# A graph network on one core: edges scattered and counted in two parts of 429 and 377 columns

**Trace summary.** How to read it: one execution, slowest core, us unless ns; L and a number is a source line. 1 busy time by engine, 2 the same in 40 slices (tenths; PEclk the granted TensorE clock), 3 DMA queues, 4 the chain that set the end, 5 groups by cost and what they waited for, 6 DMA issues and landing times. The chain is left out here.

```text
span 7084.0 us, 136739 instructions
## 1 busy us (share of the span) xinstructions
PE 5028.7 (71%) x29725; PEld 3356.8 (47%) x29725; DVE 4578.9 (65%) x11217; ACT 3196.1 (45%) x9222; POOL 3278.3 (46%) x3737
## 2 busy tenths in 40 slices
PE   8500002777323787888997999996999996999995
PEld 4200000322223233334445777774777775777774
DVE  9600001999899998942005777775877775777776
ACT  0000001555432886820004666664666664666664
POOL 1777775111110000000005777775777775777773
PEclk9655556999777998999998999998999998999997
DMA  0010000111686221255765887776777776787775
GB/s 18 16 26 2 2 2 23 72 75 70 226 287 215 76 69 52 68 195 212 276 249 138 192 190 186 185 186 138 190 191 183 187 186 146 192 189 186 184 186 123
DMA packets 933921, 989.66 MB, mean 140 GB/s; under 512 B 134280, under 2 KB 808197, under 8 KB 917536
## 3 DMA queue, kind: packets, MB, share of 16 engines
q1 hardware_dynamic: 805268, 701.32, 34.7%
q0 software_dynamic: 127664, 286.49, 16.7%
q10 hardware_dynamic: 864, 0.40, 0.0%
HBM read 680.67 MB, written 414.38 MB: 155 GB/s over the span
## 5 line engine op out<-in xcount | busy, mean ns | idle before, releaser
L1817 POOL DMA_INDIRECT hop_tail_rows<-nodes,hop_tail_at x2496 | 2362.5, 947 | 2391.5 <-DVE hop_tail_at L1967 1668.3
L1923 ACT ACTIVATE hop_ex<-hop_ps_logit,hop_neg_max 128x128 f32<-128x128 f32 x2496 | 882.8, 366 | 689.4 <-DVE hop_neg_max L1995 674.0
L2025 DVE SCALAR_TENSOR_TENSOR hop_state<-hop_state,hop_scale,hop_ps_sum 128x128 f32<-128x128 f32 x2496 | 862.0, 345 | 67.5 <-PE hop_ps_sum L1866 1.1
L1866 PEld LDWEIGHTS hop_ps_sum<-hop_rt,hop_exT 128*128 128x128 f32 x4992 | 652.5, 192 | 325.8 <-issue 195.0
L930 POOL DMA_INDIRECT slots<-edges_rec,edges_pos_i x689 | 666.5, 967 | 212.5 <-issue 209.5
L1880 PE MATMUL hop_ps_logit<-hop_right,hop_left 128*128 128x128 f32 x4992 | 723.7, 288 | 0.0
L1859 PE MATMUL hop_ps_right<-hop_rtT,graph_kw 128*128 128x512 f32 x1248 | 698.3, 642 | 1.0 <-ACT hop_rtT L1910 1.0
L1246 PE MATMUL asum_ps<-asum_e_all,asum_lhs 128*99 128x416 f32 (+3 forms) x1600 | 574.8, 502 | 153.6 <-DVE asum_e_all L1209 153.6
L1880 PEld LDWEIGHTS hop_ps_logit<-hop_right,hop_left 128*128 128x128 f32 x4992 | 604.7, 191 | 141.7 <-issue 141.7
L1866 PE MATMUL hop_ps_sum<-hop_rt,hop_exT 128*128 128x128 f32 x4992 | 665.7, 276 | 6.2 <-ACT hop_exT L1915 6.1
L2006 DVE TENSOR_TENSOR hop_rt<-hop_tail_rows,hop_ps_rel 128x512 f32<-128x512 f32 x624 | 429.0, 688 | 310.9 <-DMA hop_tail_rows<-nodes,hop_tail_at 272.7
(11 more groups left out here) (453 smaller groups left out, 9304.2 us busy)
## 6 DMA issues: line engine op xcount, KB each, us to landing
state<-hop_state SPq DMA_DIRECT2D x624, 258.0 KB
hop_left<-left SPq DMA_DIRECT2D x2496, 64.0 KB
cum<-count_cum POOLq DMA_DIRECT2D x368, 391.0 KB
layers_cnt<-cnt SPq DMA_DIRECT2D x75, 1562.5 KB, 6.9
hop_kinds<-type_rows SPq DMA_DIRECT2D x207, 384.0 KB
cntT<-split_cntT POOLq DMA_DIRECT2D x25, 1600.0 KB, 9.3
hop_tail_rows<-nodes,hop_tail_at POOLq DMA_INDIRECT x2496
split_cum<-cum SPq DMA_DIRECT2D x25, 1564.0 KB
```

What stands on the lines that cost most here:

```text
L1817: pool.indirect_dma_start(tail_rows[b][:, j, :], None, table_rows, bass.IndirectOffsetOnAxis(ap=tail_at[b][:, j:j + 1], axis=0)).then_inc( ...
L1866: mm = nc.tensor.matmul(ps_sum[s.slot(SUMS)][:, u * D:(u + 1) * D], exT[s.slot(2)][:, j * P:(j + 1) * P], rt[s.slot(6)][:, j, :], start=(j ...
L1923: act_ex = nc.scalar.activation(ex[s.slot(2)][:, at], ps_logit[s.slot(2)][:, at], ACT.Exp, bias=neg_max[s.slot(2)][:, u:u + 1], accum_out= ...
L2025: nc.vector.scalar_tensor_tensor(state[b][:, u, 0:D], was, scale[n][:, u:u + 1], ps_sum[s.slot(SUMS)][:, u * D:(u + 1) * D], ALU.mult, ALU ...
```

**Timings so far.**

| what | value |
|---|---|
| time, median of 3 | 7075.78 us |
| profiled execution, its time / its span | 7086.7 us / 7084.0 us |
| first and last indirect DMA of the scatter begin | 143.8 us, 1175.1 us |
| first and last copy of a running total begin | 1213.3 us, 1811.6 us |
| first load in the split; mean of each of its two subtractions of a window | 1829.9 us; 0.97 us and 2.60 us |
| DVE busy from 500 to 1100 us | 0 |
| granted TensorE clock, mean of the span | 0.881 |

**Task.**

```python
# 3125 nodes of 128 features, 103125 edges (src, dst, type)
xt = (x @ W.T + bias).reshape(n, 4, 32)
alpha = leaky_relu(alpha_src[src] + alpha_dst[dst], 0.2)
ex = exp(alpha - segment_max(alpha, dst)[dst])
out = segment_sum(xt[src] * (ex / (segment_sum(ex, dst)[dst] + 1e-16)), dst)
x = layernorm(x + out)
...  # a mean layer, three sum layers, then three hops over typed edges
```

**Change tried.** The edge columns are cut into parts of 429 and 377 columns. The first part is scattered in `sort_edges` (12 rounds) and `scatter_and_project` (21 rounds), and its records carry a flag bit (4096). `count_pairs` runs twice. Its first call reads the slots, counts the first part and stores running totals into a first tensor by SyncE, while GpSimd scatters the second part; GpSimd begins that once the slots have been read. The second call reads the slots again, counts the second part into a second tensor and writes the tables as before. A group has two chunks, not three, and the calls have 368 and 344 groups. In the split SyncE loads from the first tensor, and GpSimd then adds the second tensor's values onto the same tile by an accumulating DMA.

```diff
-EARLY = 9
+EARLY = 12
-JC = 3
-NR = 4
+JC = 2
+NR = 2
+PARTS = (33 * SCAT_COLS, EC - 33 * SCAT_COLS)
+NGS = [((EP * n + (2 * P - 2) * NB) // P + (JC - 1) * NB) // JC + 1 for n in PARTS]
+NGS = [-(-n // CUMS) * CUMS for n in NGS]
+NIS = [n * JC for n in NGS]
+FLAG = 4096
...
-                    c.link(nc.vector.tensor_copy(rec[:, :, 3].bitcast(I32), dst[:, :]))
+                    c.add(nc.vector.tensor_scalar(rec[:, 0:PARTS[0], 3].bitcast(I32), dst[:, 0:PARTS[0]], FLAG, None, ALU.bitwise_or))
+                    c.link(nc.vector.tensor_copy(rec[:, PARTS[0]:EC, 3].bitcast(I32), dst[:, PARTS[0]:EC]))
...
+            def groups_of(h):
...   (the tables of groups of one part: where each bucket starts, ends, is picked)
+            groups_of(0)
+            groups_of(1)
...
-def count_pairs(nc, d, k):
+def count_pairs(nc, d, k, h):
+    NI, NG, RI = NIS[h], NGS[h], RIS[h]
+    bits = 4032 + (FLAG if h else 0)
...
+            if h == 0:     # SyncE, first call
+                def step(t, b, kk):
+                    word = sp.value_load(group_word[0:1, bass.ds(t, 1)], min_val=0, max_val=127 + NB)
+                    to, last = word & 127, word >> 7
+                    sp.wait_ge(copied, (t + 1) * 2)
+                    sp.dma_start(d.cum[0][bass.ds(to, 1), :, :].rearrange("s p f -> p (s f)"), cum[b][:, :], cond=last).then_inc(cum_out[b], 16)
+                ring(sp, NG, CUMS, step)
+                for b in range(CUMS):
+                    sp.wait_ge(cum_out[b], 16 * (NG // CUMS))
+                return
...
+            if h == 0:     # GpSimd, first call
+                pool.wait_ge(rec_in, 32 if rest else 16)
+                rounds = EC // SCAT_COLS
+                for r in range(PARTS[0] // SCAT_COLS, rounds):
+                    pool.wait_ge(k.scattered[r % 2], 16 * SCAT_COLS * (r // 2))
+                    pool.sem_inc(issue_step, 1)
+                    for j in range(r * SCAT_COLS, (r + 1) * SCAT_COLS):
+                        pool.indirect_dma_start(d.slots, bass.IndirectOffsetOnAxis(ap=k.pos_i[:, j:j + 1], axis=0),
+                                                k.rec[:, j, :].bitcast(I32), None).then_inc(k.scattered[r % 2], 16)
...
-                             d.cum[bass.ds(t * Q, Q), :, :].rearrange("s p f -> p s f")).then_inc(cum_in[b], 16)
+                             d.cum[0][bass.ds(t * Q, Q), :, :].rearrange("s p f -> p s f")).then_inc(part_in[b], 16)
...
+            def step(t, b, kk):     # GpSimd, in the split
+                pool.wait_ge(part_in[b], (kk + 1) * 16)
+                pool.sem_inc(k.issue, 1)
+                pool.dma_start(cum[b][:, :].rearrange("p (s f) -> p s f", f=QC),
+                               d.cum[1][bass.ds(t * Q, Q), :, :].rearrange("s p f -> p s f"), accum_op=ALU.add).then_inc(cum_in[b], 16)
+                if used(kk) or b:
+                    store(t - 1, (b - 1) % B)
...
-            rounds = EC // SCAT_COLS     # scatter_and_project
+            rounds = PARTS[0] // SCAT_COLS
...
-            count_pairs(nc, d, k)
+                count_pairs(nc, d, k, 0)
+            count_pairs(nc, d, k, 1)
```

More of the change, by code:

```diff
@@ L47 @@
 NBK = -(-NCK // P)
-JC = 3
-NR = 4
+JC = 2
+NR = 2
 CUMS = 8
[L51 to L54, removed]
+PARTS = (33 * SCAT_COLS, EC - 33 * SCAT_COLS)
+NGS = [((EP * n + (2 * P - 2) * NB) // P + (JC - 1) * NB) // JC + 1 for n in PARTS]
+NGS = [-(-n // CUMS) * CUMS for n in NGS]
+NIS = [n * JC for n in NGS]
+RIS = [n // NR for n in NIS]
+NS = max(NIS + [NU])
+FLAG = 4096
 HALF = EC // 2
@@ L265, in sort_edges @@
                                               "group_at", "group_end", "lead", "less", "offset", "lo", "hi", "window", "bucket",
-                                              "sub_end", "sub_last", "head_sub")}
+                                              "sub_end", "sub_last", "head_sub", "at", "many")}
         col_i = {n: m.sb(n, [NB, 1], I32) for n in ("subs_i", "start_i", "chunk_i", "end_i", "groups_i")}
[L268 to L272, removed]
+        steps_i = m.sb("steps_i", [P, NS], I32)
+        steps = m.sb("steps", [P, NS])
+        hot = m.sb("hot", [NB, NS])
+        hot_up = m.sb("hot_up", [NB, NS])
+        chunk_row = m.sb("chunk_row", [P, NS])
         window_row = m.sb("window_row", [P, NU])
-        end_row = m.sb("end_row", [P, NI])
-        bucket_row = m.sb("bucket_row", [P, NG])
-        ends_row = m.sb("ends_row", [P, NG])
+        end_row = m.sb("end_row", [P, NS])
+        bucket_row = m.sb("bucket_row", [P, max(NGS)])
+        ends_row = m.sb("ends_row", [P, max(NGS)])
         block_at = m.sb("block_at", [P, NBK])
@@ L327, in _ @@
             nc.gpsimd.iota(spare[:, :], [[1, EC]], base=NCK * P, channel_multiplier=0).then_inc(iotas_written, 1)
-            nc.gpsimd.iota(steps_i[:, :], [[1, NI]], base=0, channel_multiplier=0).then_inc(iotas_written, 1)
+            nc.gpsimd.iota(steps_i[:, :], [[1, NS]], base=0, channel_multiplier=0).then_inc(iotas_written, 1)
             nc.gpsimd.memset(empty[:, :, :], 0.0).then_inc(empties_set, 1)
@@ L364, in _ @@
                     mm.then_inc(place_ready, 1)
-            pe.wait_ge(column_ready, 3)
-            nc.tensor.matmul(small_ps[0:NB, 3:4], before[:, :], col["groups"][:, :], start=True, stop=True).then_inc(summed, 1)
             def spread(name, what, n):
@@ L373, in _ @@
             spread.done = 0
-            for name in ("lead", "less", "offset", "bucket", "group_end"):
-                for r in range(NR):
-                    spread(name, hot[:, r * RI:(r + 1) * RI], RI)
+            for h, RI in enumerate(RIS):
+                pe.wait_ge(column_ready, 3 + h)
+                nc.tensor.matmul(small_ps[0:NB, 3 + h:4 + h], before[:, :], col["groups"][:, :], start=True, stop=True).then_inc(summed, 1)
+                for name in ("lead", "less", "offset", "bucket", "group_end"):
+                    for r in range(NR):
+                        spread(name, hot[:, r * RI:(r + 1) * RI], RI)
             for name in ("window", "sub_at"):
@@ L466, in _ @@
                     c.link(nc.vector.tensor_copy(rec[:, :, 2], typ[:, :]))
-                    c.link(nc.vector.tensor_copy(rec[:, :, 3].bitcast(I32), dst[:, :]))
+                    c.add(nc.vector.tensor_scalar(rec[:, 0:PARTS[0], 3].bitcast(I32), dst[:, 0:PARTS[0]], FLAG, None, ALU.bitwise_or))
+                    c.link(nc.vector.tensor_copy(rec[:, PARTS[0]:EC, 3].bitcast(I32), dst[:, PARTS[0]:EC]))
                 dve.wait_ge(placed, (h + 1) * NB)
                 nc.vector.tensor_copy(pos_i[:, at], pos[:, at]).then_inc(half_ready, 1)
-            c.link(nc.vector.tensor_copy(col_i["start_i"][:, :], col["start"][:, :]))
@@ L472, in _ @@
[L472 to L496, removed]
@@ L497, in _ @@
-            c.link(nc.vector.tensor_scalar(col["group_end"][:, :], col["group_end"][:, :], -1.0, None, ALU.add))
-            c.link(nc.vector.tensor_scalar(pick[:, :], pick[:, :], col["bucket"][:, :], None, ALU.is_equal))
             def ask(n):
@@ L505, in _ @@
             ask.done = 0
[L507 to L532, removed]
+            def groups_of(h):
+                NI, NG, RI = NIS[h], NGS[h], RIS[h]
+                if h == 0:
+                    c.add(nc.vector.tensor_copy(col["many"][:, :], upto[:, PARTS[0]:PARTS[0] + 1]))
+                    c.link(nc.vector.tensor_copy(col["at"][:, :], col["start"][:, :]))
+                else:
+                    c.link(nc.vector.tensor_tensor(col["at"][:, :], col["at"][:, :], col["many"][:, :], ALU.add))
+                    c.link(nc.vector.tensor_tensor(col["many"][:, :], col["tot"][:, :], col["many"][:, :], ALU.subtract))
+                c.link(nc.vector.tensor_copy(col_i["start_i"][:, :], col["at"][:, :]))
+                c.link(nc.vector.tensor_scalar(col_i["chunk_i"][:, :], col_i["start_i"][:, :], 7, None, ALU.logical_shift_right))
+                c.link(nc.vector.tensor_copy(col["chunk_at"][:, :], col_i["chunk_i"][:, :]))
+                c.link(nc.vector.tensor_scalar(col_i["end_i"][:, :], col["at"][:, :], col["many"][:, :], P - 1.0, ALU.add, ALU.add))
+                c.link(nc.vector.tensor_scalar(col_i["end_i"][:, :], col_i["end_i"][:, :], 7, None, ALU.logical_shift_right))
+                c.link(nc.vector.tensor_copy(col["chunk_end"][:, :], col_i["end_i"][:, :]))
+                c.link(nc.vector.tensor_tensor(col["groups"][:, :], col["chunk_end"][:, :], col["chunk_at"][:, :], ALU.subtract))
+                c.link(nc.vector.tensor_scalar(col["groups"][:, :], col["groups"][:, :], JC - 1.0, float(-(-2 ** 15 // JC)), ALU.add, ALU.mult))
+                c.link(nc.vector.tensor_copy(col_i["groups_i"][:, :], col["groups"][:, :]))
+                c.link(nc.vector.tensor_scalar(col_i["groups_i"][:, :], col_i["groups_i"][:, :], 15, None, ALU.logical_shift_right))
+                c.link(nc.vector.tensor_copy(col["groups"][:, :], col_i["groups_i"][:, :]))
```

(93 more changed lines are left out.)

**Forecast.** The prediction took GpSimd's issue to bound the scatter and VectorE the count, one after the other. From 7076 us it took 200 for the hidden count, added 20 for blocks and 60 for the split: 6956 us, range 6870 to 7080.

**After the run.** The edit cost 2.9% of the run time.

The kernel takes 7283.28 us (median, 7280.76 to 7290.13), where the kernel before takes 7075.48 us in the same comparison: 1.0294 times as long, 95% interval 1.0276 to 1.0312. The change costs 208 us. The profiled execution after has a span of 7280.8 us, against 7084.0 us.

A forecast was written before the change was run, and what follows sets the result against it.

The forecast's parts named there:

- What bounds the count: Count before the change: VectorE sets the pace, 1.65 us a group of three; a group of two was taken at 1.18 us.
- The second count: Count left on the path after the scatter: 344 groups at 1.18 us, 406 us, which is 200 us less than 606.
- The first count hides under the scatter: First part's count, 434 us and some 25 us of loading, stays hidden beside 483 us of scattering 377 columns.
- The scatter keeps its pace, and the blocks cost about 20 us: GpSimd's scatter beside the count: little slowing from 1.28 us a column; extra block and second slot read cost about 20 us.
- The split gives back 60 us: Split, 25 windows: the accumulating load makes DMA the limit at 19 to 24 us a window, 60 us lost.
- The sum: Whole kernel: 7076 - 200 + 20 + 60 = 6956 us, with chance 0.82 of being faster by over 0.2%.
- The way to end slower: Split and counts: load worth three plain ones or more, groups held to 1.4 us, 7171 us; 0.12 for slower by over 0.2%.

**Why the prediction was wrong.**

The forecast was 6956 us, 120 us faster; the kernel takes 7283 us, 208 us slower. The main cause is that the count's pace is set by the engine that issues the conditional stores, at 1.5 to 1.7 us a group however little the group holds, and the change has 712 groups in place of 368. So up to the split, where 180 us were to be saved, 78 us were lost, and the accumulating load in the split cost more than twice what was taken for it. With groups of two chunks as the only edit, the kernel before went from 7085.6 to 7283.6 us. With the second count's stores shared between SyncE and GpSimd, the changed kernel came down to 7103.9 us. With the accumulating load left out, and the second part's counts with it, it came down to 7155.5 us. No run has both edits; added up, they give an estimate of 7283 - 179 - 128 = 6976 us, near the forecast, so these two terms hold nearly all of the miss.

- **What bounds the count** (said to be VectorE, 1.65 us for a group of three). This step failed: the issuing engine bounds it. In the middle of the count before, GpSimd ran its string of register instructions and the store without waiting once in 345 steps, at 1.65 us a group, and a group of two took 1.68 us on it after. With two engines issuing, a group of two took 1.13 us and VectorE was 98% busy, so the 1.12 us of work taken for VectorE was close to right. That VectorE's sum for three met the measured pace was luck. The sum adds the busy times of two rows that overlap by 0.12 us a group. The engine as a whole, in the count of the kernel before (stretch, busy us of PE, PEld, DVE, ACT and POOL, granted clock, DMA share, GB/s), was busy 533 of 570 us for 350 groups, 1.52 us each, and 6.5% idle:

```profile
1230.00:1800.00 570.00, 409.08 (x2097) 169.60 (x2097) 532.89 (x1398) 330.86 (x700) 66.20 (x345) 1.00 0.17 69
```

- **The second count** (406 us expected). It took 575 us from first to last store, 169 us more.
- **The first count hides under the scatter** (434 us expected, beside 483 us of scatter). It took 557 us on SyncE and ended 70 us after the scatter. The overlap was real and the count too long for it.
- **The scatter keeps its pace, and the blocks cost about 20 us.** The blocks' cost was about right and the pace was not. The scatter's last column began 52 us later: 6 us had come before the first part ended, 16 us are the pause between its parts, from 705.1 to 721.9 us, and the other 30 us lie on the 377 columns beside the count. That the median issue was 958 ns both with VectorE sorting and without did not carry over to the count, where it was 1025 ns.
- **The split gives back 60 us** (40 to 160 thought possible). The mechanism was right and its size was off. The stage grew by 132 us, and leaving out the accumulating load gave 128 us back. The load moves 1564 KB a window. Its packets of 3128 bytes took 269 ns on average in the trace, where the plain load's took 171 ns before and 143 ns after. It costs between one and a half and two plain loads, near the upper end of what was allowed for.
- **The sum.** By the moments in the two traces, the slots were read for the last count 114.5 us late where 20 were expected (95 us), the stage from there to the split saved 36 us and not 200 (164 us), the split cost 132 us and not 60 (72 us), and the rest took 14 us less. That is 317 us, and the two traces differ by as much: 197 us slower by their spans where 120 us faster was forecast. The medians differ by 208 us, as the profiled execution before was 11 us above its kernel's median.
- **The way to end slower** that was named (a load worth three plain ones or more, and groups held to 1.4 us by TensorE and ScalarE) had the sign, but neither price and the wrong engine. ScalarE's waits for TensorE were not the limit.

The sign of it stood in the profile before. ScalarE had waited 109.9 us for its stores to free one of eight buffers, with the DMA engines under 0.2 busy; with a ring that deep and so low a load, that points at the issue. GpSimd's stores began 1.4 to 2.1 us apart, with its idle time put down to "issue" or to ScalarE:

```profile
1501.54 0.04 POOL L641 DMA_DIRECT2D cum<-count_cum  x1 [0.83 <-ACT count_cum L739]
1503.27 0.04 POOL L641 DMA_DIRECT2D cum<-count_cum  x1 [1.69 <-issue]
1505.14 0.54 POOL L641 DMA_DIRECT2D cum<-count_cum  x1 [1.83 <-ACT count_cum L739]
1506.53 0.04 POOL L641 DMA_DIRECT2D cum<-count_cum  x1 [0.85 <-ACT count_cum L739]
```

**What to carry to other kernels.**

In a loop whose iterations end in a store with a computed address, count the issuing engine's register instructions as an engine's work of its own. Smaller iterations multiply that price. Where two engines could each explain a pace, as VectorE and GpSimd seemed to at 1.65 us, compare each one's busy time in the stretch with its length, rather than the sum of its rows: VectorE still had 6.5% to spare. Then ask of each what happens to its time under the change: one shrank with the group and the other did not. And before adding a transfer to a stage, take its price per packet of that kind, and compare the stage's DMA share with what is left to 1.

**What the runs showed of the hardware.**

- A skipped conditional store takes 0.044 us on GpSimd, but its whole step takes 1.46 us, nearly all of it register instructions and the gaps between them. With the real stores, the long loads and the loop's turns the average is 1.60 to 1.72 us, and 1.52 to 1.55 us on SyncE.
- A load of one word from a tile into a register took 0.29 us on GpSimd, at times 0.55 us. The Trainium skill, page DMA: Bandwidth & Descriptors, section Latency and other measured facts, gives a floor of about 600 ns for a `tensor_load`; here the measurement is lower, and it decides.
- An accumulating DMA from memory into a tile took 269 ns for a packet of 3128 bytes, with the DMA engines' share at 1.00, against 143 ns for a plain one in the same stretch. The Trainium skill, page DMA: Bandwidth & Descriptors, section SWDGE vs HWDGE vs iDMA, says that only GpSimd can issue an accumulating DMA. This kernel issues it there; no run here tries another engine.
- The scatter's issue on GpSimd slowed with VectorE's load beside it: 1.27 us a column with VectorE idle, 1.34 us with it about 74% busy, 1.43 us with it 99% busy.
